# Gate columns by turns of a zero-step column, six more products of zeros, one key part block later

## The chip, the cores and the metric

The kernel runs on one core of a Trainium2 chip. It is written for the engines themselves: each engine has its own stream of instructions, and semaphores order them across the streams. TensorE (PE in the profile) multiplies from SBUF into PSUM, VectorE (DVE), ScalarE (ACT) and GpSimd (POOL) compute, SyncE (SP) issues most transfers. The metric is the device time of one execution in microseconds.

## The reference, cut to what matters

Twelve layers are added to x (2 batches of 128 rows of 256): four groups, each a cross attention, a layer over the rows themselves and a feed-forward layer. The change touches work of the first four layers:

```python
x = x + L0_xattn(layernorm(x), ctx_2048, mask)      # scores against 2048 context rows per batch
x = x + L0_attn(layernorm(x), ...)                  # the memory layer (mLSTM) and a gated MLP
x = x + L0_ffn(layernorm(x), ...)                   # 16 experts, the best 2 of each row
x = x + L1_xattn(layernorm(x), ctx_2048, ctx_2048)  # 16 heads, causal, keys and values are the context

# inside the memory layer, for each batch and each of 8 heads
logfg = log_sigmoid(f_pre)
Fcum  = cumsum(logfg)                               # over the 128 rows
Dmat  = Fcum[:, None] - Fcum[None, :] + i_pre[None, :]
Dmat  = where(causal, Dmat, -inf)
m     = max(Dmat, axis=-1)
C     = (q @ k.T / sqrt(16)) * exp(Dmat - m)
n     = maximum(abs(sum(C, axis=-1)), exp(-m))
h     = (C / n) @ v
```

## The kernel before

The context's transposed keys (2 MB per batch) stay in SBUF. The work is one long order per engine; the class names are those of the code.

**The beginning.** `build` gives TensorE 18 products of zeros (`first_warmth`, L271, bf16, 128x512) while the inputs arrive, then the turns of the first norm's result (`Norm.tensor`, L277), 4 more products of zeros (L3204), and then `Cross.tensor`: scores of batch 0 (L309; each float32 product of 128x512 is two passes in the profile), the first piece of a later layer's keys and values (`early.tensor`, L1395 and L1403), scores of batch 1. DVE takes the maximum of the scores in two halves (L390), ACT the exponential (L375).

**The memory layer** is `Mlstm`. Its column is gg = 15 i_pre - Fcum (L912, 128 rows by 8 heads per batch). Every row of Dmat needs this column as a row, for 8 heads: a 128x1024 tile that holds gg[t, h] along the free axis, the same in all partitions. Before, DVE multiplies the identity by gg (L921, `dg`, a diagonal for each head), and TensorE multiplies ones by that (L1054) into banks 1 and 2. DVE then adds the causal mask (L924), takes the maximum (L925), subtracts it (L926); ACT takes the exponential (L1002); DVE multiplies by the scores of bank 3 and 4 (L934). TensorE turns the result (L1060), ACT and DVE copy banks 1 and 2 to `probT` (L1006, L941), and TensorE multiplies by the values (L1067). On TensorE's order, for each batch: scores (L1047), the products of ones, two early pieces, the turns, 4 products to keep the clock (`keep_warm`, L264), the values. Early pieces wait for ACT's copies of the piece before (L1417, L1422). Semaphore `l0_steps` counts DVE's steps, four for a batch; TensorE waits for step 4b + 1 (the diagonal) ahead of the products of ones.

**Key parts.** `Split.gpsimd` makes 16 blocks on POOL: each cuts a 128x512 part of the keys into three bf16 parts (L1693 to L1696) and sends them to DRAM (L1697, 384 KB), with two buffers. `BEFORE_MLSTM` and the others say how many blocks are made by which point. Blocks 12 and 13 are made when the first round of experts has its up products (`block_up` 7), blocks 14 and 15 inside `Causal.gpsimd` after the sixth round's (`block_up` 12). After them POOL waits for the experts' end and sets rows of the keys (L1821).

**Experts.** The rows' tokens are put in 8 rounds of up to 4 groups of 32. For the first four rounds the experts' weights are loaded ahead; for the others DVE finds which expert each group has (L822 to L844), SyncE reads those numbers (L548) and issues the weights' transfers (L554, 30 of them). A round on TensorE: gather (L676), up (L638), turn (L666), down (L654), combine (L685); DVE prepares picks (L785, L789) and gives (L808, L809).

Of the kernel before, what the change touches and what calls it, by code (L numbers as in the profile page):

```python
# [9 lines left out]
ALU = mybir.AluOpType  # L10
# [3 lines left out]
P = 128  # L14
B = 2
# [90 lines left out]
class Core:  # L106
# [37 lines left out]
    def s(self, name):  # L144
        if name not in self.sems:
            self.sems[name] = self.ctx.enter_context(self.nc.semaphore(name))
        return self.sems[name]
# [8 lines left out]
def bc(ap, axis, n):  # L156

    shape = list(ap.shape)
    shape.insert(axis, n)
    return ap.unsqueeze(axis).broadcast_to(shape)  # L160
# [106 lines left out]
def first_warmth(k, pe, n):  # L267

    zero = flat(k.attT)[:, 0:320].bitcast(BF16)
    for _ in range(n):  # L270
        pe.matmul(k.bank(6), zero[:, 0:P], zero[:, P:P + 512], start=True, stop=True)  # L271
# [598 lines left out]
class Mlstm:  # L870
# [4 lines left out]
    def vector(k, dve, o):  # L875
        s, w, H = k.s, k.w0, 8
        dve.wait_ge(s("w0_in"), 16)
        t = k.att
# [6 lines left out]
        for b in range(B):  # L885
            last = dve.scalar_tensor_tensor(t[:, b], k.xn[:, b], k.st[:, 38 + b:39 + b], w("norm1_w"), ALU.mult, ALU.mult)
# [22 lines left out]
        gg = k.small[:, 64:80].rearrange("p (b h) -> p b h", b=B)  # L909
        dve.wait_ge(s("l0_proj"), 4)  # L910
        o.step(dve.tensor_copy(nf, k.ps[:, 5, 32:48].rearrange("p (b h) -> p b h", b=B)))
        o.step(dve.scalar_tensor_tensor(gg, g[:, :, 0:8], 15.0, nf, ALU.mult, ALU.add))  # L912
        dg = k.big[:, 0:1024].rearrange("p (h t) -> p h t", h=8)
        mx = k.small[:, 80:88]
        enm = k.small[:, 88:96]
        den = k.small[:, 96:104]
# [1 line left out]
        dm = k.big[:, 1024:2048].rearrange("p (h t) -> p h t", h=8)  # L918
        cc = k.big[:, 2048:3072].rearrange("p (h t) -> p h t", h=8)
        for b in range(B):  # L920
            o.step(dve.tensor_tensor(dg, bc(k.const("ident"), 1, 8), bc(gg[:, b], 2, P), ALU.mult))  # L921
            dve.sem_inc(s("l0_steps"), 1)
            dve.wait_ge(s("l0_products"), 4 * b + 2)
            o.step(dve.tensor_tensor(dm, k.bank(1, 1024, 2).rearrange("p (h t) -> p h t", h=8), bc(k.const("neg"), 1, 8), ALU.add))  # L924
            o.step(dve.tensor_reduce(mx, dm, AX.X, ALU.max))  # L925
            o.step(dve.tensor_tensor(dm, dm, bc(mx, 2, P), ALU.subtract))  # L926
            o.step(dve.tensor_tensor(enm, nf[:, b], mx, ALU.subtract))
            dve.sem_inc(s("l0_steps"), 1)
            if b == 0:
                dve.wait_ge(s("l0_scalar"), 3)  # L930
                output_gate(0)
            dve.wait_ge(s("l0_scalar"), 6 + 2 * b)
            dve.wait_ge(s("l0_products"), 4 * b + 1)
            o.step(dve.tensor_tensor(cc, dm, k.bank(3, 1024, 2).rearrange("p (h t) -> p h t", h=8), ALU.mult))  # L934
            dve.sem_inc(s("l0_steps"), 1)
            o.step(dve.tensor_reduce(den, cc, AX.X, ALU.add))
            o.step(dve.scalar_tensor_tensor(den, den, -1.0, den, ALU.mult, ALU.max))
            o.step(dve.tensor_tensor(den, den, enm, ALU.max))
            o.step(dve.reciprocal(den, den))
            dve.wait_ge(s("l0_products"), 4 * b + 3)  # L940
            dve.tensor_copy(k.probT[:, 512:1024], k.bank(2)).then_inc(s("l0_steps"), 1)  # L941
            dve.wait_ge(s("l0_products"), 4 * b + 4)
            hb = t[:, b].rearrange("p (h d) -> p h d", h=8)
            sq = k.big[:, 3072:3328].rearrange("p (h d) -> p h d", h=8)
            o.step(dve.tensor_tensor(hb, k.ps[:, 5, D:2 * D].rearrange("p (h d) -> p h d", h=8), bc(den, 2, 32), ALU.mult))
            o.step(dve.tensor_tensor(sq, hb, hb, ALU.mult))
            o.step(dve.tensor_reduce(ssq[:, b], sq, AX.X, ALU.add))
# [17 lines left out]
        for b in range(B):  # L965
            last = dve.scalar_tensor_tensor(t[:, b], k.xn[:, b], k.st[:, 38 + b:39 + b], w("norm2_w"), ALU.mult, ALU.mult)
# [48 lines left out]
    def tensor(k, pe, early):  # L1015
        s, w = k.s, k.w0
# [8 lines left out]
        for b in range(B):  # L1025
            last = project(k, pe, k.ps[:, 1, b * D:(b + 1) * D], k.xT, b, w("wv", DC), D)
# [3 lines left out]
        for b in range(B):  # L1030
            last = project(k, pe, k.ps[:, 2, b * D:(b + 1) * D], k.xT, b, w("w_og", DC), D)
        last.then_inc(s("l0_proj"), 1)
        qz = k.qz.rearrange("p (h t) -> p h t", h=8)
        kT = k.attT.rearrange("p b c t -> p (b c t)")

        early.tensor(pe, 3)
        pe.wait_ge(s("l0_scalar"), 5)
# [5 lines left out]
        for b in range(B):  # L1043
# [6 lines left out]
            pe.wait_ge(s("l0_steps"), 4 * b + 1)  # L1050
            if b >= 1:
                pe.wait_ge(s("l0_steps"), 4 * b)
            for h in range(2):
                last = pe.matmul(k.ps[:, 1 + h, :], k.const("ones"), k.big[:, h * 512:(h + 1) * 512], start=True, stop=True)  # L1054
            last.then_inc(s("l0_products"), 1)
            early.tensor(pe, 4 + 2 * b)
            early.tensor(pe, 5 + 2 * b)
# [16 lines left out]
        for b in range(B):  # L1074
            last = project(k, pe, k.ps[:, 5, b * D:(b + 1) * D], k.xT, b, w("w_out", DC), D)
# [597 lines left out]
class Split:  # L1673

    BLOCKS = [(i, b, c) for b in range(B) for c in range(DC) for i in range(4)]
    BEFORE_MLSTM, BEFORE_MLP, BEFORE_EXPERTS, BEFORE_CAUSAL = 6, 8, 12, 14

    def __init__(self, k, scratch):
        self.k, self.scratch = k, scratch
# [89 lines left out]
class Causal(Keys):  # L1769
# [39 lines left out]
    def gpsimd(self, pool, o, split):  # L1809
        k, s = self.k, self.s  # L1810
# [4 lines left out]
        pool.wait_ge(k.s("block_up"), 6)  # L1815
        o.step(pool.tensor_scalar(self.neg_t, k.const("drop_T"), -BIG, None, ALU.mult))
        pool.sem_inc(s("masks"), 1)
        pool.wait_ge(k.s("block_up"), 6 + 6)
        split.gpsimd(pool, o, split.BEFORE_CAUSAL, len(split.BLOCKS))
        pool.wait_ge(k.s("l0_proj"), 6 + ROUNDS)  # L1820
        pool.memset(k.kt[96:99, 2048:4096], two_ones).then_inc(k.s("l0_vector"), 1)  # L1821
# [1306 lines left out]
def build(nc, dram, out):  # L3128
    with ExitStack() as ctx:
        k = Core(nc, ctx)  # L3130
        s = k.s
# [67 lines left out]
        def _(pe):  # L3199
# [1 line left out]
            first_warmth(k, pe, 18)  # L3201
            pe.wait_ge(s("x_const_in"), 32)
            Norm.tensor(k, pe, 0)
            first_warmth(k, pe, 4)  # L3204
            pe.wait_ge(s("xT"), 1)
            c0.tensor(pe)
            early.tensor(pe, 1)
# [302 lines left out]
```

## Time and profile before

| | |
|---|---|
| median of 3 runs | 1063.99 us (1063.32 to 1064.58) |
| profiled execution | 1064.84 us, span 1063.0 us |
| busy share of the span | PE 94%, DVE 66%, ACT 47%, POOL 23% |
| granted TensorE clock, mean | 0.997 |
| HBM read, written | 99.94 MB, 15.20 MB |

The span is the time from the first to the last instruction of the profile; some 1.84 us of the execution lie around it. A row of the timeline gives the start and the time in us, engine, line, operation, and in brackets how long the engine stood idle before it and which engine's work ended that. PEld is the weight load that goes ahead of a product. A granted clock of 1.00 is 2.4 GHz, 0.50 is 1.2 GHz.

### The profile page before, as it was taken

The page shows a single profiled execution, that of the slowest core. Times are in us where ns is not written, and L with a number is a line of the kernel's source. Part 1 is how long each engine was busy: PE and PEld are TensorE (multiplying, and loading weights), DVE is VectorE, ACT ScalarE, POOL GpSimd, SP SyncE. Part 2 cuts the span into 40 slices and gives each one's busy share as a digit, 9 for nine tenths or more (in the row PEclk, how much of TensorE's full clock was granted, in tenths as well). Part 3 has the DMA queues.
Part 4 walks back from the last instruction along what each step waited for, and adds up shares of the span by engine and source line. Part 5 has one row for each costly group of instructions (what it writes and reads, how often), then busy time and mean ns, then how long its engine had stood idle before and what let it go on. Part 6 is the DMA issues. An engine that isn't in the chain of part 4 may idle for free.

```text
span 1063.0 us, 23424 instructions
## 1 busy us (share of the span) xinstructions
PE 997.4 (94%) x9600; PEld 794.5 (75%) x9600; DVE 706.1 (66%) x1352; ACT 500.6 (47%) x889; POOL 239.5 (23%) x361
## 2 busy tenths in 40 slices
PE   8999899889999899999889899999999999999886
PEld 3765675457766457777766789999999999999764
DVE  3746347588874678888546686766666576777467
ACT  3142222267764378888665443433333233332475
POOL 4630534421231000000014321111000233332130
PEclk9999999999999999999999999999999999999999
DMA  9771878957765161000231000131111121100000
GB/s 380 309 245 74 281 302 322 349 133 209 192 184 185 42 209 65 2 2 2 68 132 40 1 2 21 40 120 52 49 41 41 60 70 61 60 21 11 2 2 11
DMA packets 42778, 116.66 MB, mean 110 GB/s; under 512 B 4656, under 2 KB 13360, under 8 KB 41008
## 3 DMA queue, kind: packets, MB, share of 16 engines
q1 hardware_dynamic: 38768, 103.56, 28.7%
q0 software_dynamic: 2752, 9.44, 2.5%
q10 hardware_dynamic: 1152, 2.16, 0.5%
q8 instruction: 76, 1.25, 0.5%
q14 instruction: 30, 0.25, 0.1%
HBM read 99.94 MB, written 15.20 MB: 108 GB/s over the span
## 4 chain that ended last, share of the span: by engine, by line
PE 64%; DVE 12%; issue 3%; SPq 2%; ACT 2%; DMA 1%; POOL 1%; POOLq 0%; DVEq 0%; ACTq 0%
PE ps L2600 11%; PE ps L2557 10%; PE ps L2114 6%; PE ps L1740 6%; PE ps L2455 5%; PE ps L2444 4%; PE ps L2105 3%; PE ps L1902 3%; PE ps L1913 3%; PE ps L433 2%; SPq L554 2%; PE ps L1748 1%; PE ps L2464 1%; DVE arena L2751 1%; DMA arena<-experts_in 1%
## 5 line engine op out<-in xcount | busy, mean ns | idle before, releaser
L2600 PE MATMUL ps<-arena 128*128 128x129 f32 x1024 | 126.6, 276 | 1.7 <-DVE xn L2787 1.7
L2600 PEld LDWEIGHTS ps<-arena 128*128 128x128 f32 x1024 | 119.6, 191 | 2.5 <-ACT arena L2706 2.1
L2739 DVE TENSOR_REDUCE probT<-ps 128x128 f32<-128x1024 f32 x64 | 82.5, 1289 | 22.0 <-PE ps L2557 12.9
L2040 DVE TENSOR_REDUCE st<-ps 128x1 f32<-128x512 f32 x128 | 82.4, 686 | 16.6 <-PE ps L1902 14.3
L2217 DVE CUSTOM_DVE_ANT_0 arena<-ps,arena 128x1024 f32<-128x1024 f32 x64 | 75.8, 1222 | 21.6 <-PE ps L2105 18.2
L2706 ACT ACTIVATE arena<-arena 128x1024 f32<-128x1024 f32 x64 | 71.1, 1111 | 27.3 <-DVE arena L2751 27.3
L2679 ACT COPY w<-ps 128x128 f32<-128x128 f32 x32 | 8.5, 266 | 160.1 <-PE ps L2566 160.1
L2751 DVE TENSOR_TENSOR arena<-ps,probT 128x1024 f32<-128x1024 f32 x64 | 79.6, 1285 | 1.1
L1987 ACT ACTIVATE arena<-ps 128x1024 f32<-128x1024 f32 x64 | 65.7, 1029 | 27.9 <-PE ps L1913 26.9
L2114 PEld LDWEIGHTS ps<-const,arena 128*128 128x128 f32 x512 | 54.8, 141 | 31.5 <-issue 24.3
L170 POOL TENSOR_SCALAR small<-small 128x4 f32<-128x4 f32 (+1 forms) x44 | 13.3, 303 | 285.7 <-DVE small L2494 152.8
L2185 ACT ACTIVATE arena<-arena,st 128x1024 f32<-128x1024 f32 x64 | 73.9, 1156 | 0.0
L2114 PE MATMUL ps<-const,arena 128*128 128x128 f32 x512 | 69.9, 279 | 1.6 <-ACT arena L2169 1.6
L1740 PE MATMUL ps<-arena 128*17 128x128 f32 x2048 | 68.4, 274 | 0.0
L2444 PE MATMUL ps<-arena 128*128 128x128 f32 x512 | 62.4, 276 | 0.7 <-ACT arena L2487 0.7
L2455 PE MATMUL ps<-arena 128*128 128x128 f32 x512 | 62.6, 275 | 0.0
L2557 PE MATMUL ps<-arena 128*128 128x128 f32 x512 | 60.2, 276 | 2.3 <-DVE arena L2751 2.3
L2455 PEld LDWEIGHTS ps<-arena 128*128 128x128 f32 x512 | 60.3, 192 | 2.5 <-issue 2.4
L2557 PEld LDWEIGHTS ps<-arena 128*128 128x128 f32 x512 | 58.5, 192 | 3.8 <-DVE arena L2751 2.2
L2444 PEld LDWEIGHTS ps<-arena 128*128 128x128 f32 x512 | 59.6, 192 | 1.6 <-ACT arena L2487 1.2
L1740 PEld LDWEIGHTS ps<-arena 128*17 128x17 f32 x2048 | 50.4, 97 | 13.3 <-issue 7.0
L2557 PE MATMUL ps<-w,arena 128*128 128x128 f32 x512 | 60.0, 275 | 0.0
(515 smaller groups left out, 2005.7 us busy)
## 6 DMA issues: line engine op xcount, KB each, us to landing
arena<-ctxT_in SPq DMA_DIRECT2D x28, 512.0 KB, 4.1
arena<-experts_in SPq DMA_DIRECT2D x15, 768.0 KB, 5.9
arena<-experts_in SPq DMA_DIRECT2D x15, 512.0 KB, 9.0
key_parts<-w POOLq DMA_DIRECT2D x16, 384.0 KB, 6.7
arena<-key_parts SPq DMA_DIRECT2D x32, 192.0 KB, 3.3
arena<-blocks_in SPq DMA_DIRECT2D x6, 768.0 KB, 20.2
arena<-ctx_in SPq DMA_DIRECT2D x2, 2176.0 KB, 24.9
arena<-early_values SPq DMA_DIRECT2D x4, 1088.0 KB, 11.7
```

The lines of the kernel that those rows point to most:

```text
L1740: last = pe.matmul(self.k.ps[g:g + 17, bank, 0:P], self.values(u, ch), pT[:, ch * P:(ch + 1) * P], start=(ch < 4), stop=(ch + 4 >= MC))
L2040: dve.tensor_reduce(self.mx[:, u % 2, n:n + 1], k.ps[:, n % 2, :], AX.X, ALU.max).then_inc(s("reduced"), 1)
L2114: last = pe.transpose(k.ps[:, bank, ch * P:(ch + 1) * P], self.p[u % 4][:, (4 * n + ch) * P:(4 * n + ch + 1) * P], k.const("ident"))
L2185: act.activation(e, e, ACT.Exp, bias=self.nm[:, u % 2:u % 2 + 1]).then_inc(s("exp"), 1)
L2217: dve.tensor_tensor_reduce(out=self.p[u % 4][:, h * 1024:(h + 1) * 1024], in0=k.bank(2 * h, 1024, 2), in1=self.mask[:, u // 16, h * 1024:( ...
L2444: last = pe.matmul(k.ps[:, bank, t * P:(t + 1) * P], tile[:, c, t * P:(t + 1) * P], self.ctx("wk_ctx", DC)[:, c, h * DH:(h + 1) * DH], sta ...
L2455: last = pe.matmul(k.ps[:, bank, t * P:(t + 1) * P], tile[:, c, t * P:(t + 1) * P], self.ctx("wv_ctx", DC)[:, c, h * DH:(h + 1) * DH], sta ...
L2557: last = pe.matmul(k.ps[:, ch // 4, ch % 4 * P:ch % 4 * P + P], keys[:, ch * P:(ch + 1) * P], q, start=True, stop=True)
L2600: last = pe.matmul(k.ps[:, 7, 0:DH + 1], self.prob(u)[:, ch * P:ch * P + P], v, start=(ch == 0), stop=(ch == MC))
L2706: act.activation(e, e, ACT.Exp).then_inc(s("c3_exp"), 1)
L2739: dve.tensor_reduce(self.largest[:, h * P:(h + 1) * P], bank.rearrange("p (c t) -> p t c", t=P), AX.X, ALU.max).then_inc(s("c3_max"), 1)
L2751: dve.tensor_tensor(self.prob(u)[:, lo:hi].rearrange("p (c t) -> p c t", t=P), k.bank(0, hi, 5)[:, lo:hi].rearrange("p (c t) -> p c t", t= ...
```

## The change

Three edits. In the memory layer the diagonal and its products of ones go; TensorE makes the same tile by 8 turns per batch (a product with the identity as moving operand), whose stationary operand is the 128x1 column read 128 times with a step of zero. `l0_steps` is counted so that for batch 0 the turns wait for gg, and for batch 1 for DVE's copy of bank 2 in batch 0. Ahead of the first scores there are 10 products of zeros where there were 4. Block 13 of the key parts is made with blocks 14 and 15, and these are released by the fifth round of experts where it was the sixth.

```diff
--- before.py
+++ after.py
@@ -910,7 +910,6 @@
         dve.wait_ge(s("l0_proj"), 4)
         o.step(dve.tensor_copy(nf, k.ps[:, 5, 32:48].rearrange("p (b h) -> p b h", b=B)))
         o.step(dve.scalar_tensor_tensor(gg, g[:, :, 0:8], 15.0, nf, ALU.mult, ALU.add))
-        dg = k.big[:, 0:1024].rearrange("p (h t) -> p h t", h=8)
         mx = k.small[:, 80:88]
         enm = k.small[:, 88:96]
         den = k.small[:, 96:104]
@@ -918,8 +917,8 @@
         dm = k.big[:, 1024:2048].rearrange("p (h t) -> p h t", h=8)
         cc = k.big[:, 2048:3072].rearrange("p (h t) -> p h t", h=8)
         for b in range(B):
-            o.step(dve.tensor_tensor(dg, bc(k.const("ident"), 1, 8), bc(gg[:, b], 2, P), ALU.mult))
-            dve.sem_inc(s("l0_steps"), 1)
+            if b == 0:
+                dve.sem_inc(s("l0_steps"), 1)
             dve.wait_ge(s("l0_products"), 4 * b + 2)
             o.step(dve.tensor_tensor(dm, k.bank(1, 1024, 2).rearrange("p (h t) -> p h t", h=8), bc(k.const("neg"), 1, 8), ALU.add))
             o.step(dve.tensor_reduce(mx, dm, AX.X, ALU.max))
@@ -938,7 +937,7 @@
             o.step(dve.tensor_tensor(den, den, enm, ALU.max))
             o.step(dve.reciprocal(den, den))
             dve.wait_ge(s("l0_products"), 4 * b + 3)
-            dve.tensor_copy(k.probT[:, 512:1024], k.bank(2)).then_inc(s("l0_steps"), 1)
+            dve.tensor_copy(k.probT[:, 512:1024], k.bank(2)).then_inc(s("l0_steps"), 2 - b)
             dve.wait_ge(s("l0_products"), 4 * b + 4)
             hb = t[:, b].rearrange("p (h d) -> p h d", h=8)
             sq = k.big[:, 3072:3328].rearrange("p (h d) -> p h d", h=8)
@@ -1032,6 +1031,7 @@
         last.then_inc(s("l0_proj"), 1)
         qz = k.qz.rearrange("p (h t) -> p h t", h=8)
         kT = k.attT.rearrange("p b c t -> p (b c t)")
+        gg = k.small[:, 64:80].rearrange("p (b h) -> p b h", b=B)
 
         early.tensor(pe, 3)
         pe.wait_ge(s("l0_scalar"), 5)
@@ -1050,8 +1050,8 @@
             pe.wait_ge(s("l0_steps"), 4 * b + 1)
             if b >= 1:
                 pe.wait_ge(s("l0_steps"), 4 * b)
-            for h in range(2):
-                last = pe.matmul(k.ps[:, 1 + h, :], k.const("ones"), k.big[:, h * 512:(h + 1) * 512], start=True, stop=True)
+            for h in range(8):
+                last = pe.transpose(k.ps[:, 1 + h // 4, h % 4 * P:h % 4 * P + P], gg[:, b, h:h + 1].broadcast_to([P, P]), k.const("ident"))
             last.then_inc(s("l0_products"), 1)
             early.tensor(pe, 4 + 2 * b)
             early.tensor(pe, 5 + 2 * b)
@@ -1673,7 +1673,7 @@
 class Split:
 
     BLOCKS = [(i, b, c) for b in range(B) for c in range(DC) for i in range(4)]
-    BEFORE_MLSTM, BEFORE_MLP, BEFORE_EXPERTS, BEFORE_CAUSAL = 6, 8, 12, 14
+    BEFORE_MLSTM, BEFORE_MLP, BEFORE_EXPERTS, BEFORE_CAUSAL = 6, 8, 12, 13
 
     def __init__(self, k, scratch):
         self.k, self.scratch = k, scratch
@@ -1815,7 +1815,7 @@
         pool.wait_ge(k.s("block_up"), 6)
         o.step(pool.tensor_scalar(self.neg_t, k.const("drop_T"), -BIG, None, ALU.mult))
         pool.sem_inc(s("masks"), 1)
-        pool.wait_ge(k.s("block_up"), 6 + 6)
+        pool.wait_ge(k.s("block_up"), 6 + 5)
         split.gpsimd(pool, o, split.BEFORE_CAUSAL, len(split.BLOCKS))
         pool.wait_ge(k.s("l0_proj"), 6 + ROUNDS)
         pool.memset(k.kt[96:99, 2048:4096], two_ones).then_inc(k.s("l0_vector"), 1)
@@ -3201,7 +3201,7 @@
             first_warmth(k, pe, 18)
             pe.wait_ge(s("x_const_in"), 32)
             Norm.tensor(k, pe, 0)
-            first_warmth(k, pe, 4)
+            first_warmth(k, pe, 10)
             pe.wait_ge(s("xT"), 1)
             c0.tensor(pe)
             early.tensor(pe, 1)
```

## Rows read from the trace of the kernel before

**Rows 1.** The page, part 1: busy time, share and instructions of each engine.
```profile
PE 997.4 (94%) x9600; PEld 794.5 (75%) x9600; DVE 706.1 (66%) x1352; ACT 500.6 (47%) x889; POOL 239.5 (23%) x361
```

**Rows 2.** Windows: stretch, length, busy time of each engine, granted clock, DMA share, GB/s.
```profile
0.00:11.75 11.75, 7.96 (x28) 3.19 (x29) 2.81 (x13) 1.87 (x2) 1.68 (x7) 1.00 0.85 326
11.75:15.25 3.50, 3.50 (x6) 1.44 (x5) 2.76 (x1) 2.87 (x3) 3.35 (x3) 0.52 1.09 461
15.25:110.00 94.75, 89.87 (x505) 56.61 (x504) 53.01 (x89) 29.39 (x46) 39.76 (x44) 1.00 0.59 228
```

**Rows 3.** Timeline of 0 to 60 us, TensorE.
```profile
8.29 1.03 PE L271 MATMUL ps<-attT 128*128 128x512 bf16 x4
...
11.23 8.80 PE L309 MATMUL ps<-arena,xT 128*128 128x512 f32 x16 [1.91 <-DMA arena<-ctxT_in]
...
19.97 1.92 PE L1395 MATMUL ps<-arena,w 128*32 128x512 f32 x16
...
24.35 3.67 PE L309 MATMUL ps<-arena,xT 128*128 128x512 f32 x8 [0.54 <-ACT arena L375]
```

**Rows 4.** Timeline of 0 to 60 us, DVE; then line L395's ns (min/median/max).
```profile
12.38 2.76 DVE L3367 TENSOR_SCALAR arena<-arena 128x4096 f32<-128x4096 uint8 x1 [3.41 <-DMA arena<-mask_in]
...
20.17 0.06 DVE L388 MEMSET st<- 128x1 f32 x1 [2.09 <-PE ps L309]
...
L395 DVE TENSOR_TENSOR st<-st x2: 383/716/1049, 21.5 to 33.7; 128x1 f32<-128x1 f32 x2
```

**Rows 5.** Timeline of 71 to 76 us, the first batch's gate columns.
```profile
71.76 2.03 PE L1047 MATMUL ps<-attT,arena 128*128 128x128 f32 x16
72.36 1.23 DVE L921 TENSOR_TENSOR arena<-const,small 128x1024 f32<-128x1024 f32 x1
...
73.70 1.98 PE L1054 MATMUL ps<-arena,const 128*128 128x512 f32 x4
75.62 0.64 PE L1395 MATMUL ps<-arena,w 128*32 128x512 f32 x4
```

**Rows 6.** Timeline of 81 to 93 us: turns, and the second batch's gate columns.
```profile
81.93 1.22 DVE L934 TENSOR_TENSOR arena<-arena,ps 128x1024 f32<-128x1024 f32 x1
...
83.83 1.04 PE L1060 MATMUL ps<-const,arena 128*128 128x128 f32 x8
84.70 1.03 PE L264 MATMUL ps<-ident 128*128 128x512 bf16 x4
...
87.74 2.03 PE L1047 MATMUL ps<-attT,arena 128*128 128x128 f32 x16
90.65 1.98 PE L1054 MATMUL ps<-arena,const 128*128 128x512 f32 x4 [0.88 <-DVEq L922]
```

**Rows 7.** Line L309 up to 40 us, weight loads: ns of one, min/median/max.
```profile
L309 PEld LDWEIGHTS ps<-arena,xT x32: 186/190/338, 11.2 to 31.3; 128*128 128x128 f32 x32
```

**Rows 8.** Windows, timeline and chain of 174 to 206 us: the experts' end.
```profile
174.00:206.00 32.00, 27.28 (x254) 14.90 (x253) 18.16 (x40) 8.20 (x23) 13.17 (x15) 1.00 1.04 408
...
182.54 1.05 PE L654 MATMUL ps<-arena 128*32 128x256 f32 x16
...
195.70 1.92 PE L638 MATMUL ps<-arena 128*32 128x512 f32 x12 [1.20 <-DMA arena<-experts_in]
...
193.35 11.49 DMA arena<-experts_in
```

**Rows 9.** Timeline of POOL from 100 us on, and landing of its transfers (us).
```profile
170.15 0.62 POOL L1693 CAST w<-arena 128x512 bf16<-128x512 f32 x1
...
187.67 0.61 POOL L1693 CAST w<-arena 128x512 bf16<-128x512 f32 x1 [9.54 <-PE ps L638]
...
208.04 1.80 POOL L1821 MEMSET arena<- 3x2048 f32 x1 [9.81 <-PE ps L685]
...
key_parts<-w POOLq DMA_DIRECT2D x8, 384.0 KB, 6.7
```

**Rows 10.** Line L789, a pick on DVE: ns of one, min/median/max.
```profile
L789 DVE SCALAR_TENSOR_TENSOR arena<-arena,small x16: 337/350/1330, 159.7 to 186.8; 128x128 f32<-128x128 f32 x16
```

## The prediction

> **What bounds the kernel now.** I read the page first: TensorE is busy 94% of the span [rows 1]. Such a mean doesn't say what an edit is worth, so I then read the three stretches that the diff touches: the windows and timeline of the first 25 us (the products of zeros), the timeline of 71 to 93 us (the memory layer's gate columns), and POOL, the DMA share and the chain of 165 to 208 us (the key part block). The first two are bound by TensorE with short hand-overs to DVE and ACT; the third is bound by transfers. Nothing later waits for a fixed moment: what these stretches gain is handed on, unless a transfer swallows it.
>
> **Products of zeros.** After the first norm's turns TensorE runs 4 products of zeros, 1.03 us from 8.29 us, and then stands idle 1.91 us until the first context keys land, at 11.23 us [rows 3]. From 11.75 to 15.25 us the mean granted clock is 0.52, the lower level of 1.2 GHz, and then 1.00 again, which is 2.4 GHz, until 110 us and beyond [rows 2]. Six products more cost 6 x 0.21 us (the 1.03 us hold four, and the last one's tail of 0.17 us) = 1.3 us, so they end at about 10.6 us: 0.6 us ahead of the keys, and nothing queued behind them could run sooner. Their own cost is 0; if the keys came earlier by more than 0.6 us, the rest would show. The idle time ahead of the scores falls from 1.9 to 0.6 us, as short as the pause of 0.54 us [rows 3] after which the clock stayed at 1.00.
>
> If the clock then stays up, the scores save 3.5 us x (1 - 0.52) = 1.7 us. A second count agrees: 16 passes of 128x512 took 8.80 us, while 8 at full clock took 3.67 us [rows 3], which makes some 7.1 us for 16.
>
> Is it on the path? DVE stood idle 2.09 us for the second half of these scores [rows 4]; ACT's exponential followed, and TensorE's next scores waited 0.54 us for that [rows 3]. One thing comes late next: DVE prepares the mask from 12.38 to 15.14 us [rows 4]. The first half of the scores would be there at about 15.0 us instead of 16.7 us, so DVE starts some 0.1 us later than the scores would allow. That half isn't the bound: the second half ends at 18.4 us instead of 20.1 us with DVE free. From there to the memory layer the order is TensorE's.
>
> One thing doesn't move along: POOL makes its blocks at its own pace and slows small operations of DVE. The same 128x1 maximum (L395) took 0.38 us once and 1.05 us another time [rows 4], and the exponential waits for it. A new alignment can give or take 0.7 us, so this part is -1.7 us, between -2.4 and -1.0.
>
> **Gate columns.** For each batch DVE spreads the column over a diagonal (L921, 1.23 us), and TensorE multiplies that by ones: 2 products, 4 passes, from 73.70 us until the next work starts at 75.62 us, 1.92 us [rows 5]. Now TensorE turns the column itself, 8 turns with a zero step in the stationary operand. The trace has no such weight load. The nearest rows are the 8 float32 turns of L1060: 0.87 us from their start to that of the next work, 1.04 us with the tail [rows 6]. Bounds for the zero step: DVE read the same column with a zero step in 1.23 us, against 1.22 us for a product of that size without one [rows 5, 6], so reading one address again costs nothing there, and I see no way in which it gains. At the other end stands the slowest float32 weight load of the scores, 0.34 us [rows 7], instead of 0.13 us (1.04 us / 8). I take 0.13 us, since the turns' row is the same operation.
>
> First batch: of 0.87 and 1.04 us I take the longer, as the next work here has another tile shape; 1.92 us become 1.04 us, -0.88 us. The column is ready when the diagonal started, at 72.36 us, while the scores (from 71.76 us) ran until the products of ones at 73.70 us [rows 5]: the 1.23 us of DVE were hidden by them and give nothing. What follows (early piece, maximum, exponential) waits for this work and moves along.
>
> Second batch: the count now lets the turns start when DVE has copied bank 2, long before these scores are issued, so the turns follow the scores directly. In the first batch the next product came 1.94 us after the scores' start [rows 5]; 87.74 + 1.94 = 89.68 us, where the products of ones started at 90.65 us after 0.88 us of idle time for DVE [rows 6]: -0.97 us, and -0.88 us for the shorter work. Is DVE ready to take the result? Its diagonal took 1.23 us and released TensorE at 90.65 us, so its work before that ended by 89.4 us; the turns end at 90.7 us. Together -1.85 us, and the part gives -2.7 us. With turns of 0.34 us it would be 16 x 0.21 us = 3.4 us worse, +0.7 us.
>
> To the end of the layer everything is released by TensorE, DVE or POOL in turn, so the whole 2.7 us pass.
>
> **The block made late.** Block 13 ran on POOL from 170.15 us, and after it POOL waited 9.54 us for the sixth round of experts [rows 9]. Now it is made with blocks 14 and 15, released a round earlier (TensorE's next work after that round's up products starts at 182.54 us [rows 8]). Blocks 14 and 15 took from 187.67 us to 198.2 us, where POOL fell idle for 9.81 us ahead of its next work at 208.04 us [rows 9], 5 us each. Three from 182.5 us on end at about 198 us too, or 201 us if the third waits for its buffer's transfer (6.7 us to landing [rows 9]); the idle time covers it. SyncE's queue has no wait on this block until keys that are loaded much later, and no DMA of SyncE is passed.
>
> What it frees: one of DVE's picks takes 0.35 us in the median and up to 1.33 us beside POOL [rows 10], and the rounds of experts wait for picks. This doesn't reach the end: from 163 us on the chain is SyncE's issue of the found experts' weights and their landing, 11.49 us for the last; the DMA share is 1.04 from 174 to 206 us [rows 8]. The eighth round waited 1.20 us for these transfers [rows 8], which also absorbs what block 13 now costs beside a later round, some 1 us for one pick. The block's 384 KB lie inside the saturated stretch before and after. At 408 GB/s they are 0.96 us: if they delay the last weights that is the price, and if a late block 15 slips behind them it is the gain. I take 0, between -1.0 and +1.0 us.
>
> **Sum.** -1.7 - 2.7 + 0 = -4.4 us. The profiled execution took 1064.84 us (span 1063.0 us and 1.84 us around it) and would take 1060.4 us. The median of the runs is 0.85 us below the profiled one, so I predict 1059.6 us.
>
> **Rivals.**
> 1. The clock's gain isn't there: the fall occurs in the profiled execution and not in most timed ones, or the six products don't prevent it. For it: the runs spread over 1.26 us, and the profiled one lies above all three. Against: the idle time that precedes the fall stands in every run. Time 1064.0 - 2.7 = 1061.3 us. The Trainium skill, "TensorE: Matmul & The Clock Gate", section "What's actually happening", says that the gate's watch runs free of the kernel's start; by that rule the fall may come elsewhere in other runs, which one trace can't show.
> 2. Turns in place of products let the clock fall in the memory layer. Twice 1.9 us of products become 1.0 us of turns; if a stretch like that from 11.75 us followed once, it would cost 1.7 us, leaving 1061.3 us. Against: the clock's mean was 1.00 from 15.25 to 110 us [rows 2], turns such as L1060's included. The skill's same page, section "Part 4: PE-mode transpose", says that a turn doesn't count as work for the gate as a product does; these rows neither need nor refute that, as products stood around every group.
> 3. Slower: the weight load with a zero step is dear. Sixteen turns of t us cost 16 x (t - 0.13) us more than I charge, which eats the 4.4 us from t = 0.41 us on; the bound of 0.34 us gives 1063.0 us. If the load is stretched as much as a pick beside POOL, 1.33 / 0.35 = 3.8 times [rows 10], a turn takes 0.49 us and the time is 1059.6 + 5.8 = 1065.4 us. For it: no row has this load. Against: DVE's zero-step read, 1.23 us beside 1.22 us.
> 4. The later block's transfer delays the found weights in full: 1060.6 us.
>
> **Chances.** Forecast 0.62, rival 1 0.17, rival 2 0.03, rival 3 0.06, rival 4 0.08, anything else 0.04. The forecast's own range is 1058.6 to 1060.6 us. The whole range reaches from the favourable ends, 1063.99 - 2.4 - 2.7 - 1.0 = 1057.9 us, past rival 1 to the bound of the zero step, 1063.0 us. A measurement of this kernel can tell about 0.2% (2.1 us) from no change, so faster means under 1061.9 us: the forecast, rival 4 and most of rivals 1 and 2, together 0.82; within 0.2% 0.13; slower 0.05.
>
> **What would show it.** In the changed kernel's trace: the granted clock stays 1.00 from 11 to 20 us and the first early piece starts at about 18.2 us instead of 19.97 us (else rival 1); 8 turns take about 1.0 us to the next work's start (else rival 3); the second batch's turns follow its scores without idle time; the early piece behind the turns starts 2.6 us sooner in the first batch and 4.4 us in the second; the last found weights and the end of the span come 4.4 us sooner, with the same DMA share of 1.04. A gain that is there at 110 us and gone at 208 us would mean that transfers swallowed it.

## The result and the profile after

The changed kernel took 1061.33 us in the median of 20 runs (1059.64 to 1065.64), the kernel before 1064.42 us in 20 runs beside it; the ratio is 0.9974, 95% interval [0.9963, 0.9984], so some 2.8 us (1.7 to 3.9) are gained. The time lies in the predicted range and the sign is right, but the gain is two thirds of the 4.4 us forecast, close to the 1061.3 us of rival 1 and outside the forecast's own range of 1058.6 to 1060.6 us. The profiled execution took 1059.72 us.

The page of the changed kernel, part 1: the mean shows as little as before.

```profile
PE 995.3 (94%) x9614; PEld 795.1 (75%) x9614; DVE 705.1 (67%) x1350; ACT 500.6 (47%) x889; POOL 239.7 (23%) x361
```

**First scores.** Windows of the changed kernel, as [rows 2]; the last columns are granted clock, DMA share, GB/s:

```profile
0.00:11.75 11.75, 10.39 (x35) 4.39 (x36) 3.35 (x14) 2.40 (x3) 2.79 (x8) 1.00 0.86 340
11.75:15.25 3.50, 3.50 (x10) 1.55 (x9) 3.22 (x3) 3.36 (x4) 3.36 (x3) 1.00 1.06 446
```

TensorE's timeline, as [rows 3]:

```profile
8.34 2.32 PE L271 MATMUL ps<-attT 128*128 128x512 bf16 x10
10.50 7.03 PE L309 MATMUL ps<-arena,xT 128*128 128x512 f32 x16
17.46 1.92 PE L1395 MATMUL ps<-arena,w 128*32 128x512 f32 x16
...
21.94 3.67 PE L309 MATMUL ps<-arena,xT 128*128 128x512 f32 x8 [0.63 <-ACT arena L375]
```

Line L395 on DVE, as [rows 4], ns of one (min/median/max):

```profile
L395 DVE TENSOR_TENSOR st<-st x2: 477/504/530, 19.0 to 31.3; 128x1 f32<-128x1 f32 x2
```

In this execution the clock stays at 1.00 (2.4 GHz), the scores take 7.03 us instead of 8.80, and the early piece starts 2.51 us sooner. Of that 0.73 us is the scores' earlier start, which is no work of the change. POOL's first block waits for the same keys and shows when they landed, first before, then in the changed kernel:

```profile
11.15 0.61 POOL L1693 CAST w<-arena 128x512 bf16<-128x512 f32 x1 [3.96 <-DMA arena<-ctxT_in]
...
9.97 0.61 POOL L1693 CAST w<-arena 128x512 bf16<-128x512 f32 x1 [2.73 <-DMA arena<-ctxT_in]
```

Before, TensorE waited for the keys and started 0.08 us after POOL (11.23 us). In the changed kernel the keys were there 1.18 us sooner, but the scores have no wait in their row: they start at 10.50 us, right behind the products of zeros, some 0.45 us later than the keys would have let them. The ten products were not free here. In the profiles that follow POOL's block starts between 9.92 us (e5) and 11.65 us (e2), and in four of the nine profiles with ten products (this one, e1, e6, e8) the scores start behind the products, by the same sum 0.3 to 0.5 us late. Read by itself, this profile confirms the step on the clock; the experiments do not.

**Gate columns.** TensorE and the DVE step behind it, as [rows 5, 6]:

```profile
68.83 2.03 PE L1047 MATMUL ps<-attT,arena 128*128 128x128 f32 x16
70.70 1.04 PE L1054 MATMUL ps<-const,small 128*128 128x128 f32 x8
71.66 1.92 PE L1395 MATMUL ps<-arena,w 128*32 128x512 f32 x16
71.77 1.22 DVE L923 TENSOR_TENSOR arena<-ps,const 128x1024 f32<-128x1024 f32 x1 [2.37 <-PE ps L1054]
...
83.86 2.03 PE L1047 MATMUL ps<-attT,arena 128*128 128x128 f32 x16
85.72 1.04 PE L1054 MATMUL ps<-const,small 128*128 128x128 f32 x8
86.69 1.92 PE L1395 MATMUL ps<-arena,w 128*32 128x512 f32 x16
86.88 1.22 DVE L923 TENSOR_TENSOR arena<-ps,const 128x1024 f32<-128x1024 f32 x1 [1.48 <-PE ps L1054]
```

From the scores' start to that of the early piece both batches take 2.83 us. Before it was 75.62 - 71.76 = 3.86 us and, with the row of the kernel before that follows [rows 6] on TensorE, 92.56 - 87.74 = 4.82 us:

```profile
92.56 1.92 PE L1395 MATMUL ps<-arena,w 128*32 128x512 f32 x16
```

So the batches gain 1.03 and 1.99 us. No turn waits, and DVE stands ready for both results.

**Block and experts' end.** The window, moved 6.7 us so that the same work is looked at, as [rows 8]:

```profile
167.30:199.30 32.00, 27.98 (x266) 14.93 (x254) 19.40 (x38) 8.47 (x24) 14.07 (x15) 1.00 1.03 407
```

The eighth round on TensorE's timeline, and then the last weights in the chain, as [rows 8]:

```profile
189.03 1.92 PE L638 MATMUL ps<-arena 128*32 128x512 f32 x12 [0.76 <-DMA arena<-experts_in]
```

```profile
186.75 11.45 DMA arena<-experts_in
```

POOL's timeline, as [rows 9], the first and the third of the late blocks and what follows them:

```profile
175.84 0.61 POOL L1693 CAST w<-arena 128x512 bf16<-128x512 f32 x1 [9.03 <-PE ps L638]
...
187.09 0.60 POOL L1693 CAST w<-arena 128x512 bf16<-128x512 f32 x1 [0.82 <-DMA arena<-experts_in]
...
201.40 1.80 POOL L1821 MEMSET arena<- 3x2048 f32 x1 [9.08 <-PE ps L685]
```

The picks on DVE, as [rows 10]:

```profile
L789 DVE SCALAR_TENSOR_TENSOR arena<-arena,small x16: 340/352/1324, 153.7 to 181.8; 128x128 f32<-128x128 f32 x16
```

The transfers are as full as before (1.03, 407 GB/s), the last weights still take 11.45 us, and POOL still has 9 us to spare. The longest pick (1330 ns before, 1324 ns after) did not move: it stands beside block 12, which both kernels make at the same point. What moved with block 13 is a second pair of picks, which took 1.39 us before and takes 1.96 us beside the late blocks, where an undisturbed pair takes 0.61 us. Both pairs, before and then after:

```profile
167.34 1.83 DVE L789 SCALAR_TENSOR_TENSOR arena<-arena,small 128x128 f32<-128x128 f32 x2
173.42 1.39 DVE L789 SCALAR_TENSOR_TENSOR arena<-arena,small 128x128 f32<-128x128 f32 x2
...
161.39 1.82 DVE L789 SCALAR_TENSOR_TENSOR arena<-arena,small 128x128 f32<-128x128 f32 x2
181.15 1.96 DVE L789 SCALAR_TENSOR_TENSOR arena<-arena,small 128x128 f32<-128x128 f32 x2
```

Where the time went between the two profiled executions: the memory layer's first scores start 2.93 us sooner (71.76 to 68.83), its second early piece 5.87 us, the eighth round's up products 6.67 us (195.70 to 189.03), and the span ends 5.1 us sooner. Of this lead 1.6 us are lost after 219 us, most of it in the causal layers. This is one pair of executions; the timed runs gain 2.8 us.

### The profile page after: what moved, and what is told of

Same layout as the page of the kernel before. It is cut to its first block, busy times and chain, and to the rows that moved or that the text cites. A ratio compares the mean times of both kernels' runs of the same rounds, so it can differ in the third digit from the quotient of the medians.

```text
span 1057.9 us, 23450 instructions
## 1 busy us (share of the span) xinstructions
PE 995.3 (94%) x9614; PEld 795.1 (75%) x9614; DVE 705.1 (67%) x1350; ACT 500.6 (47%) x889; POOL 239.7 (23%) x361
## 4 chain that ended last, share of the span: by engine, by line
PE 65%; DVE 12%; issue 3%; ACT 2%; SPq 2%; DMA 1%; POOL 1%; POOLq 0%; DVEq 0%; ACTq 0%
PE ps L2600 11%; PE ps L2557 10%; PE ps L2114 6%; PE ps L1740 6%; PE ps L2455 5%; PE ps L2444 4%; PE ps L2105 3%; PE ps L1902 3%; PE ps L1913 3%; PE ps L433 2%; SPq L554 2%; PE ps L1748 1%; PE ps L2464 1%; DVE arena L2751 1%; DMA arena<-experts_in 1%
```

## The experiments

All were timed beside the kernel before, those of one group on one chip. The mean granted clock of each timed run is the measure that settles most of it: a fall to the lower level costs about 0.0016 of that mean (half the clock for the 3.5 us of [rows 2], out of 1063 us), and a run without one ahead of the last 7 us has 0.998 or more: so it is in all 14 profiles, and none with such a fall reaches it. The table gives, for each, the ratio to the kernel before, the median, and the clock.

| kernel | ratio [95%] | median us | mean clock | runs at 0.998 or more |
|---|---|---|---|---|
| before (three groups) | 1 | 1063.3, 1064.2, 1063.1 | 0.9964 | 27 of 94 |
| changed (first comparison) | 0.9974 [0.9963, 0.9984] | 1061.33 | 0.9961 | 4 of 20 |
| e1_zeros | 1.0004 [0.9990, 1.0017] | 1063.95 | 0.9966 | 5 of 12 |
| e2_columns | 0.9978 [0.9966, 0.9989] | 1061.70 | 0.9958 | 2 of 12 |
| e3_block | 1.0002 [0.9990, 1.0014] | 1063.15 | 0.9962 | 2 of 12 |
| e4_all | 0.9974 [0.9962, 0.9987] | 1060.48 | 0.9960 | 3 of 12 |
| e5_cold | 0.9996 [0.9982, 1.0009] | 1063.49 | 0.9954 | 0 of 12 |
| e6_cover | 0.9964 [0.9950, 0.9979] | 1060.30 | 0.9982 | 9 of 10 |
| e7_wait | 0.9986 [0.9974, 0.9998] | 1062.23 | 0.9956 | 1 of 12 |
| e8_dense | 0.9980 [0.9969, 0.9990] | 1061.29 | 0.9959 | 1 of 12 |
| e9_cover4 | 0.9967 [0.9955, 0.9978] | 1060.00 | 0.9976 | 5 of 9 |
| e10_cover10 | 0.9966 [0.9954, 0.9978] | 1060.07 | 0.9970 | 3 of 6 |
| e11_after | 0.9982 [0.9971, 0.9993] | 1061.32 | 0.9963 | 6 of 12 |
| e12_twice | 1.0007 [0.9995, 1.0019] | 1063.79 | 0.9958 | 3 of 12 |

**e1_zeros: the products of zeros alone, in the kernel before.**

```diff
-            first_warmth(k, pe, 4)
+            first_warmth(k, pe, 10)
```

> Only the six more products of zeros. Theory (the fall of the clock at the first scores goes, in every run): 1.7 us faster than before, between 1.0 and 2.4 us; in the trace the granted clock is 1.00 from 11 to 20 us and the first early piece starts some 1.7 us after a shorter time from the first score than before (7.0 us instead of 8.7 us). Rival (most timed runs of before don't have this fall, or one comes elsewhere instead): within 0.7 us of before, with a mean clock in the timed runs that differs from run to run.

Measured 1.0004: nothing, at most 1.1 us of gain. Its profile has no fall at the first scores, but three elsewhere. Windows of the three (clock third from the end):

```profile
119.85:123.20 3.35, 3.35 (x9) 2.59 (x9) 0.00 (x0) 0.27 (x1) 3.11 (x5) 0.52 1.05 297
280.30:283.60 3.30, 3.30 (x40) 1.82 (x39) 1.74 (x5) 1.13 (x3) 0.60 (x3) 0.52 0.38 113
1048.30:1051.60 3.30, 2.84 (x27) 2.53 (x26) 2.10 (x7) 1.80 (x4) 0.75 (x2) 0.52 0.00 0
```

The first of them on TensorE's timeline: a pause of 1.75 us, one of 0.68 us, and then 8.86 us for products that take 7.17 us in the changed kernel's profile, behind the same two pauses.

```profile
117.54 0.65 PE L277 MATMUL ps<-const,att 128*128 128x128 f32 x4 [1.75 <-DVE att L966]
118.87 8.86 PE L440 MATMUL ps<-xT,arena 128*128 128x256 f32 x32 [0.68 <-ACT xT L1012]
```

So falls come at other places, and the mean clock of the runs is no higher than before.

**e2_columns: the gate columns alone.** Lines 913 to 941, 1034 and 1053 of the change, with 4 products of zeros and the early block.

```diff
...
-            for h in range(2):
-                last = pe.matmul(k.ps[:, 1 + h, :], k.const("ones"), k.big[:, h * 512:(h + 1) * 512], start=True, stop=True)
+            for h in range(8):
+                last = pe.transpose(k.ps[:, 1 + h // 4, h % 4 * P:h % 4 * P + P], gg[:, b, h:h + 1].broadcast_to([P, P]), k.const("ident"))
```

> Only the gate columns by turns. Theory (all of the 2.9 us that the changed kernel's trace shows from 71 to 93 us reach the end): 2.7 to 2.9 us faster than before. Rival (the transfers of the found experts' weights or the loop over the causal keys swallow part of it): under 1.5 us faster, with the shift still near 2.9 us at 110 us in the trace and smaller at 208 or 330 us.

Measured 0.9978, a gain of 2.3 us (1.2 to 3.6), while the mean clock was lower than before's. Its profile shows the same 2.83 us per batch as the changed kernel's. TensorE's timeline, from the first scores on:

```profile
11.73 7.11 PE L309 MATMUL ps<-arena,xT 128*128 128x512 f32 x16 [2.31 <-DMA arena<-ctxT_in]
...
69.67 2.03 PE L1047 MATMUL ps<-attT,arena 128*128 128x128 f32 x16
...
72.50 1.92 PE L1395 MATMUL ps<-arena,w 128*32 128x512 f32 x16
...
84.69 2.03 PE L1047 MATMUL ps<-attT,arena 128*128 128x128 f32 x16
...
87.52 1.92 PE L1395 MATMUL ps<-arena,w 128*32 128x512 f32 x16
```

The first row refutes my step on the zeros: with only 4 of them and 2.31 us of idle time, more than the 1.91 us of [rows 3], the scores took 7.11 us, at full clock.

**e3_block: the block made late, alone.**

```diff
-    ... BEFORE_EXPERTS, BEFORE_CAUSAL = 6, 8, 12, 14
+    ... BEFORE_EXPERTS, BEFORE_CAUSAL = 6, 8, 12, 13
-        pool.wait_ge(k.s("block_up"), 6 + 6)
+        pool.wait_ge(k.s("block_up"), 6 + 5)
```

> Only block 13 made late. Theory (its write lies inside saturated transfers before and after): within 0.5 us of before. Rival 1 (it delays the found weights): 0.5 to 1.0 us slower. Rival 2 (the first rounds of experts run undisturbed and that reaches the end): 0.5 to 1.0 us faster; the changed kernel's trace shows 0.8 us more gain at its experts' end than at the memory layer's end, which would speak for this.

Measured 1.0002: nothing. In its profile the eighth round waits 0.43 us for weights instead of the 1.20 us of [rows 8], and a later round is held by a pick:

```profile
187.00 1.16 PE L676 MATMUL ps<-arena,xn 128*128 128x128 f32 x8 [0.50 <-DVE arena L789]
192.54 1.92 PE L638 MATMUL ps<-arena 128*32 128x512 f32 x12 [0.43 <-DMA arena<-experts_in]
```

From the first up products to the last down products the experts take 42.51, 41.49 and 41.45 us in the profiles with the early block (before, e1, e2) and 41.61, 41.82, 42.10 and 41.79 us in those with the late one (e3, after, e4, e5): no difference.

**e4_all: the three together**, the changed kernel.

> The changed kernel once more, on the same chip as its three parts. Theory (the parts add, 1.7 + 2.8 + 0): 4.5 us faster than before. Rival (the zeros' gain is mostly absent from timed runs, as in the first measurement of the ratio 0.9974): 2.8 us faster, near the columns alone.

Measured 0.9974 once more, where the columns alone measured 0.9978. Its profile has a fall behind another pause, ahead of the dense layer (1.37 us idle; the early piece takes 3.57 us where it takes 1.92 us elsewhere):

```profile
352.12 0.44 PE L277 MATMUL ps<-const,att 128*128 128x128 f32 x2 [1.37 <-DVE att L1310]
...
353.94 3.57 PE L1395 MATMUL ps<-arena,w 128*32 128x512 f32 x16
```

**e5_cold: no products of zeros at all between the turns and the scores.**

```diff
-            first_warmth(k, pe, 10)
```

> The changed kernel with no product of zeros between the first turns and the first scores: TensorE then stands idle about 2.3 to 3.5 us there, instead of 0 to 1 us. My first reading (the idle time ahead of the scores makes the clock fall): the fall stands in every execution, the scores take 8.8 us instead of 7.1 us, and the kernel is 1.7 us slower than the changed one run beside it earlier, a ratio to the kernel before of about 0.9990 instead of 0.9974. The rival that the first two sets of runs point to (whether a pause meets a fall differs from execution to execution, and most pauses don't): some share of the executions falls there, so the cost lies between 0 and 1.7 us and the runs spread more widely. If the ratio stays at 0.9974 within its interval, these products are worth nothing even against none at all.

Measured 0.9996, on the same chip as e8's 0.9980 and e7's 0.9986: 2.2 and 1.3 us slower in the median. No run reached 0.998, so by that measure each of the 12 had a fall somewhere. The scores in its profile take as long as those of [rows 3]:

```profile
10.00 8.80 PE L309 MATMUL ps<-arena,xT 128*128 128x512 f32 x16 [1.40 <-DMA arena<-ctxT_in]
```

TensorE was idle 1.28 us before the turns and 1.40 us behind them: the fall comes although both pauses together are shorter than those of e2 (1.10 and 2.31 us, with 4 products between them), which had no fall. So the length of the pauses alone does not decide it; what does, no run shows. Ten products against none are worth 1.3 to 2.2 us by these medians, about what I put on six (the intervals of e5, e7 and e8 overlap). As six more than four show no gain, the first four earn it; that is an inference, as no run here has none and four on one chip.

**e6_cover: the changed kernel with the pauses covered** in which the profiles so far had shown falls.

```diff
+        keep_warm(k, pe, 6, 3)
         turned(2)
-            keep_warm(k, pe, 6, 2)
+            keep_warm(k, pe, 11, 2)
-        keep_warm(k, pe, 13, 5)
+        keep_warm(k, pe, 16, 5)
-            if b:
-                keep_warm(k, pe, 6, 4)
+            keep_warm(k, pe, 6 if b else 2, 4)
```

> The changed kernel with products of an identity added where earlier profiles showed a lower clock after a pause: 6 before the last turn of the memory layer (pause of 1.75 us), 5 more before the first half of the dense quantized layer (pause of 1.37 us), 3 more before the second half of the differential layer's turn (0.88 us) and 2 before the last layer's first turn (0.49 us), each shorter than the pause it stands in. Theory (falls follow pauses, at a place that differs between executions): of the eight falls ahead of the last 5 us in the six profiles so far, six stood behind these pauses or the first scores; the mean granted clock of the runs rises from 0.996 to about 0.997 or more, and the kernel gets 0.5 to 1.5 us faster than the changed one, a ratio of 0.9960 to 0.9970 to the kernel before. Rival (falls come whatever stands in these pauses): ratio 0.9974, the clock's mean stays 0.996. Second rival (products of zeros and identities delay what they stand ahead of): slower than the changed kernel, and the rows of the turns behind them start later than before.

Measured 0.9964, and 9 of 10 runs at 0.998 or more. Two of the covered pauses on TensorE's timeline: the turns behind them start no later relative to what goes before, 1.75 us of idle time become 0.45, and 1.37 become 0.28.

```profile
112.62 1.46 PE L264 MATMUL ps<-ident 128*128 128x512 bf16 x6
114.53 0.66 PE L277 MATMUL ps<-const,att 128*128 128x128 f32 x4 [0.45 <-DVE att L965]
...
351.60 2.54 PE L264 MATMUL ps<-ident 128*128 128x512 bf16 x11
354.42 0.44 PE L277 MATMUL ps<-const,att 128*128 128x128 f32 x2 [0.28 <-DVE att L1311]
```

**e7_wait: the second batch's wait put back**, without the diagonal.

```diff
-            if b == 0:
-                dve.sem_inc(s("l0_steps"), 1)
+            dve.sem_inc(s("l0_steps"), 1)
...
-            ....then_inc(s("l0_steps"), 2 - b)
+            ....then_inc(s("l0_steps"), 1)
```

> The changed kernel with one thing put back: the second batch's turns of the gate column wait once more for DVE's step after the first batch (its count as in the kernel before), though DVE no longer builds a diagonal there. My sum put 0.97 us of the second batch's gain on the earlier start and 0.88 us on the shorter work. If the wait itself was the diagonal's 1.23 us, then without the diagonal DVE's count comes 1.2 us sooner and the turns still follow the scores at once: same time as the changed kernel, 1060.5 to 1061.3 us, and the same start of the second early piece (86.7 us). If DVE's other work after the first batch (its normalization) is what ends late, the turns start up to 0.97 us later and the kernel takes up to 1 us more.

In its profile (its line numbers are one lower here) the turns follow the scores at once, as without the wait:

```profile
83.82 2.03 PE L1046 MATMUL ps<-attT,arena 128*128 128x128 f32 x16
...
85.69 1.04 PE L1053 MATMUL ps<-const,small 128*128 128x128 f32 x8
```

So the earlier start comes from the diagonal's going, not from the new count. The runs took 1062.23 us in the median, above the 1060.5 to 1061.3 us expected and 0.9 us more than e8's, but the intervals overlap ([0.9974, 0.9998] and [0.9969, 0.9990]); whether the wait costs something in other executions is open.

**e8_dense: the turns with an ordinary step.** The identity stands in place of the column, so the gate columns are left out.

```diff
-... gg[:, b, h:h + 1].broadcast_to([P, P]), k.const("ident"))
+... k.const("ident"), k.const("ident"))
```

> The changed kernel, but the 16 turns of the gate columns load the identity with its ordinary step instead of a column with a zero step (the gate columns are left out: what is turned is the identity). If a zero step costs nothing in a weight load, 8 turns take 1.04 us in the profile as they do in the changed kernel, and the time is the same within the interval (ratio about 0.9974 to the kernel before). If a zero step costs something that the earlier rows hide, this kernel is faster by 16 times that: 0.1 us a turn would be 1.6 us, a ratio of 0.9959.

Measured 0.9980, and the row of the turns is that of the changed kernel:

```profile
70.75 1.04 PE L1054 MATMUL ps<-const 128*128 128x128 f32 x8
71.71 1.92 PE L1395 MATMUL ps<-arena,w 128*32 128x512 f32 x16
```

The weight loads by themselves took 137 ns each in the changed kernel and 141 ns here (medians of 16). A zero step in a weight load costs nothing: rival 3 has fallen.

**e9_cover4 and e10_cover10: the covered version with 4 and with 10 products of zeros**, e10 being e6 once more.

```diff
-            first_warmth(k, pe, 10)
+            first_warmth(k, pe, 4)
```

> The version with the pauses covered, but with 4 products of zeros ahead of the first scores, as in the kernel before, instead of 10. The other falls of the clock are then mostly gone, so a fall at the first scores stands out in the mean granted clock of each run: about 0.998 to 0.999 without it, 0.0016 less with it. Theory (with 4 products only some executions fall there): a third of the runs or fewer show the lower mean, and the kernel is 0 to 0.6 us slower than the covered version with 10 products. My prediction's step (4 products: the fall stands in every execution; 10: in none): nearly all runs show about 0.9965 to 0.997 and the kernel is 1.7 us slower than the covered version with 10.

> The version with the pauses covered (10 products of zeros) once more, on one chip beside the changed kernel and beside its twin with 4 products. Theory: 0.5 to 1.5 us faster than the changed kernel, mean granted clock 0.998 in nearly every run, a ratio to the kernel before of about 0.9965. If the first time was luck: the same time as the changed kernel.

Measured 0.9967 and 0.9966, 1060.00 and 1060.07 us: with the other falls mostly gone, six more products of zeros are still worth nothing that shows (with 9 and 6 runs, a gain of up to about 1 us would not). Five of 9 runs with 4 products were at 0.998 or more; by my prediction's step nearly none would have been. My theory was too hopeful as well: 4 of 9 are more than the third that it allowed. The scores of e9 in the profile, with 4 products:

```profile
8.41 1.03 PE L271 MATMUL ps<-attT 128*128 128x512 bf16 x4
10.15 7.11 PE L309 MATMUL ps<-arena,xT 128*128 128x512 f32 x16 [0.72 <-DMA arena<-ctxT_in]
```

That is one execution more without the fall, but not a test of the step, since its pause was only 0.72 us. Three of e10's 6 runs had a mean of 0.996, so a fall is left in some executions, not in the few that I expected. Where, no profile of the covered versions shows.

**e11_after: the changed kernel again**, for its neighbours.

> The changed kernel, unaltered, as the one against which its neighbours on this chip are read: a ratio of about 0.9974 to the kernel before, and a mean granted clock that differs from run to run between 0.993 and 0.998.

Measured 0.9982. The covered versions beside it are 1.3 us faster in the median; the intervals overlap (0.9966 [0.9954, 0.9978] and 0.9982 [0.9971, 0.9993]). That covering gains rests on its being so three times (0.9964, 0.9967, 0.9966, against 0.9974, 0.9974 and 0.9982, only the last of these on a chip shared with a covered version) and on the clock: 17 of 25 runs at 0.998 or more against 13 of 44 of the changed kernel. The covered version is clearly faster than the kernel before, probably faster than the changed one, and the one to keep.

**e12_twice: the turns issued twice.**

```diff
-            for h in range(8):
+            for h in (*range(8), *range(8)):
```

> The changed kernel with each batch's eight turns of the gate column issued twice, one after the other. If a turn costs what it does in the profile (0.12 us from start to start) and nothing else follows from it, the profile shows 16 in about 2.0 us and the kernel is 16 x 0.12 = 1.9 us slower than the changed one. If turns let the clock fall in the memory layer (rival 2 of the prediction), more of them do it more often: lower mean clocks than the changed kernel's runs, a fall behind these turns in the profile, and up to 1.7 us more beside the 1.9 us.

```profile
71.13 1.91 PE L1054 MATMUL ps<-const,small 128*128 128x128 f32 x16
72.97 1.92 PE L1395 MATMUL ps<-arena,w 128*32 128x512 f32 x16
```

Eight turns more cost 1.91 - 1.04 = 0.87 us per batch, 1.74 us in all; the spans of the profiles differ by 2.3 us and the medians by 2.5 us. No fall stands behind the turns in any profile, and the runs' mean clock, 0.9958, differs from e11's 0.9963 by less than those of 12 runs scatter. So rival 2 is not seen in any profile. It is not excluded either: over all groups, the 92 runs of kernels with the turns and without covers have a mean clock of 0.9959, the 118 runs without turns (before, e1, e3) 0.9964, a difference of 0.0005 with a standard error of 0.0002. By the slope given below that is some 0.4 us. Against the turns as its cause stands that e12, with twice as many, is no lower than e2 (0.9958 both); where those runs fall is not shown.

## Why the prediction was right, and where a term was off

- **Gate columns, -2.7 us.** Right. First batch -1.03 us for -0.88 forecast, second -1.99 for -1.85; timed alone -2.3 us (-3.6 to -1.2). The turns took the 1.04 us of the float32 turns' row, as chosen. The next work started 0.96 us after them, in spite of its other tile shape, which is nearly all of the difference. The second batch's earlier start came as forecast, and e7 gives its reason: the diagonal was the wait.
- **Block, 0 us.** Right, 1.0002 alone. The three blocks ended at 192.3 us, 16.5 us after their start (forecast 15.5 to 18.5), the third having waited for its buffer, and found cover (the profile puts that wait of 0.82 us down to the experts' transfer; in the code the block waits for its buffer's transfer alone). I read the 1.33 us as block 13's; it was block 12's and stayed. The pair that block 13 stretched moved to a later round, and neither place shows in the time.
- **Products of zeros, -1.7 us.** This term was mis-sized: in timed runs it measured +0.4 us (-1.1 to +1.8) alone, and nothing that shows in e9 against e10. The arithmetic holds for an execution in which the clock falls: 8.80 us of scores become 7.0 to 7.1. The failed sentence is "the idle time that precedes the fall stands in every run", used against rival 1. The idle time does not: with 4 products it was 1.91, 2.31, 0.62 and 0.72 us in four profiles (before, e2, e3, e9), as the keys landed sooner or later. And where it was longest, in e2, no fall came. With 10 products none of nine profiles fell there, with none the only one. In timed runs, 27 of 94 of the kernel before have no fall ahead of the end at all. The zero cost of the products hung on the same one landing time: where the keys came early, the scores waited for the products instead, 0.3 to 0.5 us. I took one execution's state for the kernel's. The warning stood in the prediction: the median lay 0.85 us below the profiled execution. I moved the base by it, and not this term.
- **Rival 1** is what came: its 1061.3 us against 1061.33. That they agree to 0.03 us is luck, since its base of 1064.0 us became 1064.42 us with 20 runs; and the measured time lies in the whole range because that range reached past this rival, to which I gave a chance of 0.17. Both of its forms hold in part: executions with 4 products may have no fall there (three profiles of four), and executions without it have falls elsewhere, at 117 to 119, 280, 354 and 1044 to 1048 us in the profiles. The Trainium skill, "TensorE: Matmul & The Clock Gate", section "What's actually happening", has the gate's watch run on without regard to a kernel's start. These rows agree: the changed kernel falls at 354 us in e4, and nowhere ahead of the last 7 us in its first profile and in e11.
- **Why the runs spread.** Within one kernel, over 247 timed runs of these kernels, the time falls by 0.77 us (standard error 0.04) for each 0.001 of mean clock. That is 1.2 us a fall at 0.0016, less than the 1.7 us of a stretch that TensorE bounds. Falls beside work that waits for something else would give such a number; the fit sees all runs as one slope and does not show whether that is the reason.

Open: e5 is slower than e8 by more than its mean clock says (0.0005 less would be 0.4 us, the medians differ by 2.2 us); a fall at the first scores may cost more than an average one. Which of e6's covers earn its gain wasn't tried.

## What to carry to other kernels

A stall or a clock fall that one profile shows is one execution's: before a gain is put on it, ask whether the timed runs have it too; their mean clocks tell how often, though not where, without a single row. The same goes for a landing time from which room for more work is worked out. Products that keep the clock up have to be judged over the whole span and by the runs' clocks: those in short pauses far from the edit seem to have moved the time when six more at the start did not. Broadcasting a column along the free axis by turns with a zero-step stationary operand is shorter than a diagonal and a product of ones (0.96 us to the next work instead of 1.92 us), and where TensorE waited for the diagonal, as in the second batch, it takes that wait away as well.

## What the runs showed of the hardware

- A stationary operand read with a zero step loads as fast as a dense one: 8 turns in 1.04 us either way, and 0.11 us for each further one (0.87 us for 8).
- The clock fell behind pauses of 1.1 to 1.9 us, and behind groups of pauses of 0.5 to 0.9 us (near 1045 us), in some executions and not in others: the pause of 1.37 us ahead of the dense layer had a fall behind it in e4 and, at 1.36 us, none in two other profiles of the same program. One pause of 2.31 us had no fall behind it (e2), one of 1.40 us did (e5).
- The first keys' landing, ahead of any edit's effect on it, varied from 9.9 to 11.7 us between executions (POOL's first block, e5 and e2), as much as the term that I put on that stretch.
